# Attention with a quantised feed-forward on one core: the first value product of a group moves from behind four scores to behind three

## The chip, the core and the metric

The kernel runs on one NeuronCore of a Trainium2 chip. The metric is the device time in microseconds (us) of one execution, lower is better. The engines of the core work at the same time and meet through semaphores: PE is the matrix engine (TensorE), DVE the vector engine, ACT the scalar engine, POOL GpSimd, and SP issues most of the transfers. An instruction can wait for a semaphore to reach a count, and what stands behind it on its engine then waits too.

## The reference

Four batches of 1024 tokens with 128 features go through a layer norm. Its result feeds an attention with 16 heads of size 8 and, in parallel, a feed-forward layer whose inputs and weights are rounded to blocks of a 4-bit format. Both are added to the input:

```python
xn = _layernorm(x, axis=-1)
x = x + attention(xn, W_qkv, b_qkv, W_out, b_out) + ffn(xn, w_gate, w_up, w_down)

att = einsum('bthd,bshd->bhts', q, k) / sqrt(8)        # 16 heads, 1024 x 1024
att_v = einsum('bhts,bshd->bthd', softmax(att), v)
```

Everything is float32. The exponentials of the softmax need the maximum of each row of `att` ahead of them.

## The kernel before

The attention is cut into 16 groups, numbered 0 to 15, of four heads each (a batch has four groups). A group is worked in 16 steps `s`; a step takes 128 keys by 512 queries for the four heads. The loops over groups and steps are written out in each engine's own program, so the order of the work on an engine is the order in the code, and no scheduler changes it.

Four kinds of work make up the steady part of a group:

- **Row scores** (`row_scores`, L1095, PE): scores with the queries on the partitions, from which the row maxima of a later stretch are taken. One *reading* covers 1024 keys: two matmuls of 512 columns into one of two buffers, `mxbank[n % 2]`. A step computes two readings, as four parts `k` = 0 to 3: parts 0 and 1 fill the reading with an even number `n`, parts 2 and 3 the odd one. Parts 0 and 2 wait (`max_read`) until DVE has done the reading before the last, whose buffer they write over.
- **Maxima** (`maxima`, L763, DVE): one reduction over 1024 columns for each reading, waiting (`max_psum`) for its second matmul. In step `s` = 0 of a group PE computes readings 8 and 9 of the group's second half, in step 1 readings 10 and 11, in step 2 readings 12 and 13, in step 3 readings 14 and 15. Between readings 12 and 13 of these, DVE takes the block maxima of the feed-forward of a later group (`h_maxima`, L719), in groups 0 to 13 only.
- **Scores and exponentials** (`scores`, L1130, PE; `exps`, L961, ACT): keys on the partitions, 512 queries. PE writes a score into one of three banks in turn, and a score waits (`probs_ready`) until ACT has read the score three places before it.
- **Values** (`weigh`, L1173, PE): the exponentials of a step times the values, summed over a half group's steps in one bank, `obank`. Four matmuls, one for each head, each 32 output rows; the sums of the last step of a group are copied out by ACT (`evacuate`, L981) before the next group's first product may write.

A row score and a score of the same part stand side by side and run at the same time on different rows of the matrix engine, so "a pair" below is both. In most steps the product of the step before is split into two pieces of 256 columns: pairs 0 and 1, first piece, pairs 2 and 3, second piece. In step 0 those pieces belong to the last step of the group before. The first product of a group cannot stand behind pairs 0 and 1 of step 1, since the sums of the group before are being copied out then, so both of its pieces stand behind pair 3.

In step `LATE` and later of the last group another function orders the work; there a product is one piece of 512 columns (`whole=True`). In steps 3, 7 and 11 a feed-forward job stands at the step's end on PE and ACT (`ffn_job`, L1145 and L1150).

Of the kernel before, what the change touches and what calls it, by code (L numbers as in the profile page):

```python
# [66 lines left out]
def wait(eng, sem, value):  # L67

    if not (isinstance(value, int) and value <= 0):
        eng.wait_ge(sem, value)  # L70


def entry(s, j):

    return s * HG + j + sum(t < s for t in JOB_STEPS)


def build(nc, x, wqkv, bqk_in, bv_in, wout, bout, wgate, wup, wdown, out):
# [10 lines left out]
    with ExitStack() as ctx:  # L89
# [122 lines left out]
        def ring(G, e):  # L212

            at = e - entry(LATE, 0)
            if G < GROUPS - 1 or at < 0:
                return bank[(G * ENTRIES + e) % 3]
            if at % 4 == 3:
                return mxbank[1][:, 512:1024]
            return bank[(G * ENTRIES + entry(LATE, 0) + at % 4) % 3]
# [13 lines left out]
        def order(G, s):  # L233
            return LATE_ORDER if G == GROUPS - 1 and s >= LATE else ORDER
# [771 lines left out]
        def _(pe):  # L1006
# [94 lines left out]
            def maxima_step(G, par, s, last, parts):  # L1101

                if s < STEPS - LEAD:
                    row_scores(G, par, 1, s + LEAD - BT, parts)
                elif not last:
                    if s == STEPS - LEAD and parts[0] == 0:
                        pe.wait_ge(stacks_in, (G + 2) * (16 * STACK_DMAS))
                    k = s - (STEPS - LEAD)
                    row_scores(G + 1, 1 - par, k // BT, k % BT, parts)

            def ring_wait(G, e):

                at = e - entry(LATE, 0)
                if G == GROUPS - 1 and at == 3:
                    pe.wait_ge(max_read, GROUPS * 32)
                elif G == GROUPS - 1 and at > 3:
                    pe.wait_ge(probs_ready, G * ENTRIES + e - 3)
                else:  # L1120
                    wait(pe, probs_ready, G * ENTRIES + e - 2)

            def scores(G, par, s, js):

                half, st = s // BT, s % BT
                for j in js:
                    e = entry(s, j)
                    ring_wait(G, e)
                    p, i = order(G, s)[j] % 2, order(G, s)[j] // 2
                    nc.tensor.matmul(ring(G, e)[:, :],  # L1130
                                     kst[64 * p:64 * p + SROWS, par, st // CT, i, st % CT * P:(st % CT + 1) * P],
                                     qst[64 * p:64 * p + SROWS, par, half, i, :],
                                     start=True, stop=True).then_inc(score_psum, 1)

            def ffn_job(G, par, s, tiles):


                e, n = entry(s, HG), JOB_STEPS.index(s)
                dst = ring(G, e)
                if n == 0:  # L1140
                    pe.wait_ge(hq_ready, tiles)
                ring_wait(G, e)
                if n < 2:
                    for j, (f0, rows) in enumerate(FT):
                        m = nc.tensor.transpose(dst[0:rows, j * P:(j + 1) * P],  # L1145
                                                hq[:, 2 * par + n, f0:f0 + rows], ident[:, :])
                else:
                    for t in range(2):
                        for j, (f0, rows) in enumerate(FT):
                            m = nc.tensor.matmul(dst[:, t * P:(t + 1) * P], hqT[0:rows, t, j * P:(j + 1) * P],  # L1150
                                                 wdT[0:rows, j, :], start=(j == 0), stop=(j == 2))
                m.then_inc(score_psum, 1)

            def weigh(G, par, s, part, whole=False):

                half, st = s // BT, s % BT

                at = 1 if half == 0 or G == GROUPS - 1 else 0
                fresh = st == 0 and (half == 0 or G == GROUPS - 1)
                if part == 0:  # L1160
                    if s == 0:
                        pe.wait_ge(vg_ready, G + 1)
                    if G == 0 and s == 0:
                        pe.wait_ge(wt_copied, 7)
                    if s == 0:
                        wait(pe, o_evac, G)
                    elif fresh:
                        pe.wait_ge(o_evac, GROUPS)
                    pe.wait_ge(probs_ready, G * ENTRIES + (entry(s, HG - 1) + 1))
                cols = slice(0, 512) if whole else slice(part * 256, (part + 1) * 256)  # L1170
                for k in range(HG):
                    i = 2 * (st * HG + k) + at
                    m = nc.tensor.matmul(obank[32 * k:32 * k + 32, cols],  # L1173
                                         v_g[:, par, i:i + 2, :].rearrange("p a b -> p (a b)"),
                                         probs[:, slot(G, s), k, cols], start=(fresh and part == 0),
                                         stop=(st == BT - 1), skip_group_check=True)
                if part == 1 or whole:
                    m.then_inc(pv_done, 1)
# [42 lines left out]
            def late_step(G, par, s):  # L1221

                if s == BT + 3:
                    spread_denominators(0)
                scores(G, par, s, (0, 1))
                if s == LATE:

                    scores(G, par, s, (2, 3))
                    project_units(s)
                elif s % BT == 2:  # L1230

                    scores(G, par, s, (2, 3))
                    project_units(s)
                    weigh(G, par, s - 2, 0, whole=True)
                else:
                    weigh(G, par, s - 2, 0, whole=True)
                    scores(G, par, s, (2, 3))
                    project_units(s)
                if s == STEPS - 1:
                    weigh(G, par, s - 1, 0, whole=True)  # L1240

            def group(G, par, first, last, tiles):
                for s in range(STEPS):
                    if s % BT == 0:
                        pe.wait_ge(qrow_in, (G * 2 + s // BT + 1) * 32)

                    if last and s >= LATE:
                        late_step(G, par, s)
                    for part in range(0 if last and s >= LATE else 2):
                        for k in (2 * part, 2 * part + 1):  # L1250
                            maxima_step(G, par, s, last, (k,))
                            scores(G, par, s, (k,))
                        if s == 1:

                            for piece in range(2 * part):
                                weigh(G, par, s - 1, piece)
                        elif s > 0:
                            weigh(G, par, s - 1, part)
                        elif not first:
                            weigh(G - 1, 1 - par, STEPS - 1, part)  # L1260
                    if s in JOB_STEPS:
                        ffn_job(G, par, s, tiles)
                if last:
                    weigh(G, par, STEPS - 1, 0, whole=True)
                    project(CHUNKS - 2, (2, 3))
# [7 lines left out]
            turn_down()  # L1273
            pe.wait_ge(ones_in, 64)
            group(0, 0, True, False, 1)
            for G in range(1, GROUPS):
                group(G, G % 2, False, G == GROUPS - 1, G + 1)
# [5 lines left out]
def slot(G, s):  # L1283

    return s % PSLOTS
# [34 lines left out]
```

## Time and profile before

| | |
|---|---|
| median of 3 runs | 781.7 us (781.61 to 783.32) |
| the profiled execution | 782.88 us |
| its span in the trace | 781.1 us |
| PE busy | 724.4 us, 93% of the span |
| DVE busy | 723.0 us, 93% |
| ACT busy | 641.1 us, 82% |
| POOL busy | 330.3 us, 42% |

The span is the time from the first to the last instruction of the trace; the execution is 1.78 us longer. PE and DVE are both at 93%, so shares alone don't tell which of the two an edit will meet. The groups repeat: from group 1 to group 13 the trace shows the same picture every 39.1 us, shifted, and rows of one group stand for all of them.

### The profile page before, as it was taken

The page shows a single profiled execution, that of the slowest core. Times are in us where ns is not written, and L with a number is a line of the kernel's source. Part 1 is how long each engine was busy: PE and PEld are TensorE (multiplying, and loading weights), DVE is VectorE, ACT ScalarE, POOL GpSimd, SP SyncE. Part 2 cuts the span into 40 slices and gives each one's busy share as a digit, 9 for nine tenths or more (in the row PEclk, how much of TensorE's full clock was granted, in tenths as well). Part 3 has the DMA queues.
Part 4 walks back from the last instruction along what each step waited for, and adds up shares of the span by engine and source line. Part 5 has one row for each costly group of instructions (what it writes and reads, how often), then busy time and mean ns, then how long its engine had stood idle before and what let it go on. Part 6 is the DMA issues. An engine that isn't in the chain of part 4 may idle for free.

```text
span 781.1 us, 16943 instructions
## 1 busy us (share of the span) xinstructions
PE 724.4 (93%) x6721; PEld 236.0 (30%) x6721; DVE 723.0 (93%) x829; ACT 641.1 (82%) x1224; POOL 330.3 (42%) x451
## 2 busy tenths in 40 slices
PE   2788868999999999999999999999999999999997
PEld 1455521232323232323232323232323232323243
DVE  7997989899999999999999999999999999999953
ACT  2775720699999999999999999999999999999983
POOL 2000048264646464646464646464646464645100
PEclk9899985699999999999999999999999999999999
DMA  5255430203030302030203230303032302030331
GB/s 155 77 151 186 144 130 3 41 3 69 6 69 5 69 6 68 7 68 5 68 5 69 59 69 4 70 5 68 6 69 59 69 5 69 5 69 5 83 98 55
DMA packets 52815, 44.37 MB, mean 57 GB/s; under 512 B 20064, under 2 KB 41840, under 8 KB 52736
## 3 DMA queue, kind: packets, MB, share of 16 engines
q1 hardware_dynamic: 52736, 43.29, 22.4%
q8 instruction: 53, 0.87, 0.5%
q14 instruction: 26, 0.21, 0.1%
HBM read 20.14 MB, written 23.09 MB: 55 GB/s over the span
## 4 chain that ended last, share of the span: by engine, by line
PE 55%; DVE 38%; SPq 2%; DMA 2%; ACT 2%; issue 1%; ACTq 0%; DVEq 0%
DVE mx L763 29%; PE obank L1173 23%; PE mxbank L1095 22%; PE bank L1150 3%; PE bank L1145 2%; SPq L314 2%; DVE amax_h L719 2%; PE bank L1130 1%; DMA stacks_dram<-qk_p 1%; PE mxbank L1208 1%; PE mxbank L1061 1%; DVE late L697 1%; DVE stats L588 1%; PE mxbank L1063 1%; DVE h_all L712 1%
## 5 line engine op out<-in xcount | busy, mean ns | idle before, releaser
L763 DVE TENSOR_REDUCE mx<-mxbank 128x1 f32<-128x1024 f32 x512 | 586.6, 1210 | 18.4 <-PE mxbank L1095 17.2
L961 ACT ACTIVATE probs<-bank 128x512 f32<-128x512 f32 x1013 | 547.3, 598 | 26.0 <-PE bank L1130 16.9
L1095 PE MATMUL mxbank<-kst,qst 48*128 48x512 bf16 x1024 | 319.2, 393 | 21.0 <-DVE mx L763 19.0
L1173 PE MATMUL obank<-probs,v_g 128*32 128x256 f32 (+1 forms) x4000 | 322.4, 397 | 0.0
L1130 PE MATMUL bank<-qst,kst 51*128 51x512 bf16 x1013 | 308.1, 384 | 0.9 <-ACT probs L961 0.8
L1173 PEld LDWEIGHTS obank<-probs,v_g 128*32 128x32 f32 x4000 | 80.7, 108 | 203.2 <-issue 115.6
L1095 PEld LDWEIGHTS mxbank<-kst,qst 48*128 48x128 bf16 x1024 | 57.2, 94 | 233.6 <-DVE mx L763 186.5
L539 POOL TENSOR_TENSOR mrow<-mxT,zero 128x32 bf16<-128x32 f32 x32 | 8.0, 251 | 244.9 <-DVE mxT L771 244.9
L443 POOL TENSOR_SCALAR late<-late 128x704 f32<-128x704 f32 x96 | 72.5, 778 | 2.7
L1130 PEld LDWEIGHTS bank<-qst,kst 51*128 51x128 bf16 x1013 | 57.9, 94 | 16.1 <-ACT probs L961 14.9
L449 POOL TENSOR_SCALAR amax_h<-amax_h 128x44 f32<-128x44 f32 x16 | 5.8, 363 | 91.4 <-DVE amax_h L719 90.2
L1061 PE MATMUL mxbank<-wguT,late 128*128 128x352 f32 x64 | 27.4, 512 | 3.7 <-ACT late L917 3.5
L923 ACT ACTIVATE probs<-mxbank 128x352 f32<-128x352 f32 x32 | 14.1, 459 | 18.4 <-PE mxbank L1063 18.3
L467 POOL TENSOR_TENSOR late<-late 128x704 f32<-128x704 f32 x16 | 26.9, 1680 | 1.3
L484 POOL TENSOR_TENSOR late<-late 128x704 f32<-128x704 f32 x16 | 26.9, 1679 | 1.3
L469 POOL TENSOR_TENSOR late<-late 128x704 f32<-128x704 f32 x16 | 26.9, 1678 | 1.3
L486 POOL TENSOR_TENSOR late<-late 128x704 f32<-128x704 f32 x16 | 26.8, 1676 | 1.3
L868 ACT ACTIVATE wdT<-obank 128x128 f32<-128x128 f32 (+1 forms) x3 | 0.6, 274 | 32.0 <-PE obank L1024 32.0
L440 POOL TENSOR_SCALAR late<-late 128x704 f32<-128x704 f32 x32 | 24.7, 772 | 2.4
L1150 PE MATMUL bank<-wdT,wguT 128*128 128x128 f32 (+1 forms) x192 | 25.6, 283 | 0.0
L1063 PE MATMUL mxbank<-wguT,late 128*128 128x352 f32 x64 | 25.4, 480 | 0.0
L530 POOL COPY v_g<-v_all 128x288 f32<-128x288 f32 x16 | 7.2, 451 | 41.3 <-PE obank L1173 41.3
(124 smaller groups left out, 526.1 us busy)
## 6 DMA issues: line engine op xcount, KB each, us to landing
stacks_dram<-qk_p SPq DMA_DIRECT2D x96, 128.0 KB
qst<-stacks_dram SPq DMA_DIRECT2D x32, 192.0 KB, 3.7
kst<-stacks_dram SPq DMA_DIRECT2D x32, 192.0 KB, 4.4
o_dram<-o_e SPq DMA_DIRECT2D x15, 256.0 KB, 3.2
o_dram<-o_e SPq DMA_DIRECT2D x15, 224.0 KB, 3.5
x_all<-in_x SPq DMA_DIRECT2D x4, 512.0 KB, 6.0
out_y<-h_all SPq DMA_DIRECT2D x7, 256.0 KB, 3.3
rowmax_dram<-mrow SPq DMA_DIRECT2D x96, 8.0 KB
```

The lines of the kernel that those rows point to most:

```text
L443: return nc.gpsimd.tensor_scalar(t, t, 1.0, by, ALU.mult, ALU.add)
L467: nc.gpsimd.tensor_tensor(h_a, h_a, h_4, ALU.subtract).then_inc(h_step, 1)
L469: nc.gpsimd.tensor_tensor(h_4, h_4, h_2, ALU.subtract).then_inc(h_step, 1)
L484: nc.gpsimd.tensor_tensor(h_2, h_2, h_4, ALU.add).then_inc(h_step, 1)
L763: nc.vector.tensor_reduce(mx[:, half, col:col + 1], mxbank[n % 2][:, :], AX_X, ALU.max).then_inc(max_read, 1)
L961: nc.scalar.activation(probs[:, slot(G, s), order(G, s)[j], :], ring(G, e)[:, :], ACT.Exp, scale=SCALE).then_inc(probs_ready, 1)
L1061: nc.tensor.matmul(mxbank[k % 2][:, 0:FF], xqT[:, c % 2, k * P:(k + 1) * P], wguT[:, 0, 0:FF], start=True, stop=True)
L1063: nc.tensor.matmul(mxbank[k % 2][:, 512:512 + FF], xqT[:, c % 2, k * P:(k + 1) * P], wguT[:, 1, 0:FF], start=True, stop=True).then_inc(gat ...
L1095: m = nc.tensor.matmul(mxbank[n % 2][:, s * 512:(s + 1) * 512], qst[64 * p:64 * p + KROWS, par, half, i, t * P:(t + 1) * P], kst[64 * p:64 ...
L1130: nc.tensor.matmul(ring(G, e)[:, :], kst[64 * p:64 * p + SROWS, par, st // CT, i, st % CT * P:(st % CT + 1) * P], qst[64 * p:64 * p + SROW ...
L1150: m = nc.tensor.matmul(dst[:, t * P:(t + 1) * P], hqT[0:rows, t, j * P:(j + 1) * P], wdT[0:rows, j, :], start=(j == 0), stop=(j == 2))
L1173: m = nc.tensor.matmul(obank[32 * k:32 * k + 32, cols], v_g[:, par, i:i + 2, :].rearrange("p a b -> p (a b)"), probs[:, slot(G, s), k, col ...
```

## The change

It concerns the program of PE alone. In step 1 of each group the first value product (that of step 0) moves from behind pair 3 to behind pair 2, ahead of pair 3, and is one piece of 512 columns in place of two pieces of 256.

```diff
                         for k in (2 * part, 2 * part + 1):
                             maxima_step(G, par, s, last, (k,))
                             scores(G, par, s, (k,))
+                            if s == 1 and k == 2:
+                                weigh(G, par, 0, 0, whole=True)
                         if s == 1:
-                            for piece in range(2 * part):
-                                weigh(G, par, s - 1, piece)
-                        elif s > 0:
+                            continue
+                        if s > 0:
                             weigh(G, par, s - 1, part)
                         elif not first:
                             weigh(G - 1, 1 - par, STEPS - 1, part)
```

The order on PE in step 1 of group 1 (the other groups read alike; `mxbank` is a row score, `bank` a score, `obank` a product, a product of one head counts once), with - for the order before and + for the order now:

```order
 L1095 MATMUL mxbank<-kst,qst 128x512 [waits max_read]
 L1130 MATMUL bank<-qst,kst 128x512 [waits probs_ready]
-L1095 MATMUL mxbank<-kst,qst 128x512
-L1130 MATMUL bank<-qst,kst 128x512 [waits probs_ready]
-L1173 MATMUL obank<-probs,v_g 32x256 [waits probs_ready,o_evac,vg_ready]
-L1173 MATMUL obank<-probs,v_g 32x256 x7
+L1173 MATMUL obank<-probs,v_g 32x512 [waits probs_ready,o_evac,vg_ready]
+L1173 MATMUL obank<-probs,v_g 32x512 x3
+L1095 MATMUL mxbank<-kst,qst 128x512
+L1130 MATMUL bank<-qst,kst 128x512 [waits probs_ready]
 L1095 MATMUL mxbank<-kst,qst 128x512 [waits max_read]
 L1130 MATMUL bank<-qst,kst 128x512 [waits probs_ready]
```

The first two rows are pair 2 of step 1, the last two pair 0 of step 2. Pair 3, which fills the second half of reading 11, went from ahead of the product to behind it; eight matmuls of 256 columns became four of 512.

The order on DVE from one group's first stretch into its second, the same before and now:

```order
L763 TENSOR_REDUCE mx<-mxbank 128x1 [waits max_psum] x13
L719 TENSOR_REDUCE amax_h<-h_all 128x44 [waits hq_ready]
L763 TENSOR_REDUCE mx<-mxbank 128x1 [waits max_psum] x3
L771 STREAM_TRANSPOSE mxT<-mx 128x32 [waits mrow_ready,max_read]
L763 TENSOR_REDUCE mx<-mxbank 128x1 [waits max_psum] x13
```

Readings 11 and 12 are the last two of the first thirteen, and the block maxima stand ahead of readings 13 to 15. Nothing moved there, nor on ACT, POOL and SP.

## Rows read from the trace of the kernel before

**Rows 1.** The page: span, and busy time, share and instructions of each engine.

```profile
span 781.1 us, 16943 instructions
PE 724.4 (93%) x6721; PEld 236.0 (30%) x6721; DVE 723.0 (93%) x829; ACT 641.1 (82%) x1224; POOL 330.3 (42%) x451
```

**Rows 2.** Chain of waits, group 1's start: start us, us, what held the end.

```profile
185.11 0.39 PE mxbank L1095
...
185.91 1.00 PE obank L1173 x16
...
187.48 1.22 DVE mx L763
...
190.69 0.39 PE mxbank L1095
```

**Rows 3.** Time line of DVE, same place: start us, us, line, operation, [idle before].

```profile
184.97 2.34 DVE L763 TENSOR_REDUCE mx<-mxbank 128x1 f32<-128x1024 f32 x2
187.48 1.22 DVE L763 TENSOR_REDUCE mx<-mxbank 128x1 f32<-128x1024 f32 x1 [0.17 <-PE mxbank L1095]
188.62 0.88 DVE L719 TENSOR_REDUCE amax_h<-h_all 128x44 f32<-128x704 f32 x1
189.42 3.47 DVE L763 TENSOR_REDUCE mx<-mxbank 128x1 f32<-128x1024 f32 x3
```

**Rows 4.** Time line of PE, same place.

```profile
183.20 0.38 PE L1130 MATMUL bank<-qst,kst 51*128 51x512 bf16 x1
183.51 0.64 PE L1173 MATMUL obank<-probs,v_g 128*32 128x256 f32 x8
184.08 0.39 PE L1095 MATMUL mxbank<-kst,qst 48*128 48x512 bf16 x1
...
185.11 0.39 PE L1095 MATMUL mxbank<-kst,qst 48*128 48x512 bf16 x1 [0.43 <-DVE mx L763]
...
185.34 0.38 PE L1095 MATMUL mxbank<-kst,qst 48*128 48x512 bf16 x1
185.52 0.39 PE L1130 MATMUL bank<-qst,kst 51*128 51x512 bf16 x1
185.84 1.07 PE L1173 MATMUL obank<-probs,v_g 128*32 128x256 f32 x16
186.84 0.39 PE L1095 MATMUL mxbank<-kst,qst 48*128 48x512 bf16 x1
...
187.07 0.38 PE L1095 MATMUL mxbank<-kst,qst 48*128 48x512 bf16 x1
...
187.95 0.39 PE L1095 MATMUL mxbank<-kst,qst 48*128 48x512 bf16 x1
...
190.69 0.39 PE L1095 MATMUL mxbank<-kst,qst 48*128 48x512 bf16 x1 [0.46 <-DVE mx L763]
```

**Rows 5.** Time line of ACT, same place.

```profile
184.37 0.60 ACT L981 ACTIVATE o_e<-obank 128x512 f32<-128x512 f32 x1
184.85 2.09 ACT L961 ACTIVATE probs<-bank 128x512 f32<-128x512 f32 x4
187.28 3.30 ACT L961 ACTIVATE probs<-bank 128x512 f32<-128x512 f32 x6 [0.34 <-PE bank L1130]
```

**Rows 6.** Time line of PE, the last group: a product in one piece.

```profile
742.50 1.07 PE L1173 MATMUL obank<-probs,v_g 128*32 128x512 f32 x8
743.50 0.39 PE L1130 MATMUL bank<-qst,kst 51*128 51x512 bf16 x1
```

**Rows 7.** Busy time in a stretch: us, engines' busy us (instructions), clock, DMA.

```profile
185.00:224.10 39.10, 38.17 (x402) 10.89 (x402) 38.06 (x39) 36.04 (x69) 20.05 (x28) 1.00 0.17 38
```

**Rows 8.** Time line of DVE: reading 12 of groups 0, 13 and 14.

```profile
148.39 1.22 DVE L763 TENSOR_REDUCE mx<-mxbank 128x1 f32<-128x1024 f32 x1 [1.58 <-PE mxbank L1095]
...
656.60 1.22 DVE L763 TENSOR_REDUCE mx<-mxbank 128x1 f32<-128x1024 f32 x1 [0.17 <-PE mxbank L1095]
...
695.70 4.61 DVE L763 TENSOR_REDUCE mx<-mxbank 128x1 f32<-128x1024 f32 x4 [0.17 <-PE mxbank L1095]
```

## The prediction

> **What bounds the kernel now.** I read the page first: PE and DVE are both busy 93% of 781.1 us [rows 1]. Two engines that full can take turns as the bound, so the shares decide nothing, and I went to the chain of waits where the change acts: the start of a group. From 185.11 to 190.69 us the chain goes PE, DVE, PE [rows 2]: PE starts pair 2 of step 1 when DVE lets it, runs the product and pairs 0 and 1 of step 2; then DVE holds the end through reading 12, the block maxima and reading 13; and PE starts pair 2 of step 3 (reading 15) only at 190.69, after 0.46 us of idling for DVE [rows 4]. So in this stretch each engine feeds the other, and what makes DVE late there makes PE late.
>
> Next I read DVE's own line. Its two reductions at 184.97 are readings 10 and 11: 2.34 us for two that last about 1.20 each means that the second started 1.14 after the first, at 186.11 [rows 3]. Back to back, reading 12 would have started at 187.25; it started at 187.48, 0.03 after the end of its second row score (187.07 plus 0.38) [rows 3, 4]. DVE loses 0.23 us there (0.17 of it appears as idle, as neighbouring spans overlap a little). Then 1.14 to the block maxima at 188.62, 0.80 to reading 13 at 189.42, and 190.56 for the end of that step of DVE, with PE's pair at 190.69, 0.13 later. Everything of this stretch thus hangs on when reading 12 starts, and reading 12 cannot start before 11 is done.
>
> The data of reading 11 were no concern: PE finished them at 185.34 plus 0.38, or 185.72, and DVE came for them at 186.11 [rows 3, 4]. That is 0.39 us of slack for pair 3.
>
> **The change part by part.** It puts the product into that slack.
>
> *Where the product starts.* Pair 2 starts at 185.11 as before, since DVE's reading 9 releases it. A product followed a pair's start after 0.31 (183.20 to 183.51) [rows 4], so the moved one starts at 185.42. Its waits are over by then: ACT began to copy out the old sums at 184.37 and started the next exponential at 184.85, the copy ending at 184.97 [rows 5]; the exponentials of step 0 stand ahead of that copy on ACT, so they are done too. I cost the wait at nothing; the cover is 0.45 us (184.97 to 185.42), and an ACT later than that would add the excess once a group. Queued behind the product are pair 3 and step 2.
>
> *What it costs.* A one-piece product took 1.00 from its start to the next matmul's (742.50 to 743.50) [rows 6]; the sixteen half-width instructions that it replaces also took 1.00 (185.84 to 186.84) [rows 4]. The granted clock is 1.00 in this group, the 2.4 GHz level [rows 7], and a row score or score lasts the same 0.39 in both places [rows 4, 6]. So the new form is worth nothing by itself. As a lower bound I take the slope between eight and sixteen of the old instructions, 1.00 less 0.57 (183.51 to 184.08), doubled: 0.86. I take 1.00, the row of the very instruction.
>
> *What the move costs.* Pair 3 now starts at 186.42 in place of 185.34, its row score ends at 186.80, and DVE starts reading 11 at 186.83. It was free at 186.11: 0.72 late. Reading 12 then starts at 187.97 in place of 187.48. The 0.72 shrinks to **0.49**, because the 0.23 that DVE used to wait for reading 12 is gone: its second row score starts at 186.87 (186.42 plus two pairs of 0.225, the distance of 186.84 and 187.07 being 0.23), so its data are there at 187.25, ahead of DVE.
>
> *What PE gains.* Pair 3's score used to wait for ACT (185.52 against the row score's 185.34) [rows 4]; behind the product it no longer does. With that, step 2 starts at 186.65 in place of 186.84. These 0.19 us go unused: pair 2 of step 2 writes over reading 11's buffer and waits until 187.97 plus 0.13, 188.10, in place of 187.95 [rows 4]. On ACT the last exponential of step 1 is some 0.4 late; it ends near 187.4, about when the product of step 1 wants it (187.4), and ACT idled 0.34 here anyway [rows 5], so I cost it at nothing. Without that cover it would be at most 0.1.
>
> *Where the 0.49 goes.* DVE: block maxima 189.11, reading 13 189.91, done 191.05; PE: pair 2 of step 3 at 191.18 in place of 190.69. Both are now late by the same 0.49, and from there the next group's pattern follows unchanged, since neither engine can make up what both have lost. PE's stall there should grow from 0.46 to about 0.8.
>
> *The sum.* The 0.17 before reading 12 stands in each of groups 1 to 15, as in 656.60 for group 13 and 695.70 for group 14 [rows 8]; thirteen groups (1 to 13) have the block maxima. 13 times 0.49 is 6.4. In groups 14 and 15 no block maxima stand between readings 12 and 13, so DVE is 0.80 further ahead of PE; the loss lies between PE's own 0.15 (188.10 against 187.95) and 0.49. In group 0 DVE waits 1.58 for reading 12 [rows 8], so a late reading 11 falls mostly into idle time: between 0 and 0.49. I take 0.25 for each of the three, the middle. Together 6.4 plus 0.75: **7.1 us**. The profiled execution took 782.88 us, so it would become 790.0; the median of the runs is 1.18 lower than that execution, so I predict **788.8 us**. A measurement of this kernel can tell about 0.3% (2.3 us) from no change; this is 0.9%.
>
> **The rivals.**
>
> *A cheaper product.* If a run of long instructions cost 0.86 in place of 1.00, reading 12 would be late by 0.35: 13 times 0.35 plus 0.5 is 5.1 us, 786.8. For it speaks only that half the instructions go; against it, two rows at 1.00 each [rows 4, 6]. The Trainium skill, TensorEngine Tiling (Array Packing), section Instruction Overhead, says that each matmul carries about 60 cycles of overhead: by that rule, as an estimate, eight fewer would save 0.2 us and leave a loss of some 4.3 us. The trace disagrees with the rule here: halving the count left 1.00 us as it was.
>
> *The loss is given back.* If PE's wait at reading 15 vanished for some other reason (DVE reordered by its other waits), PE would carry only its 0.15 at pair 2 of step 2: 15 times 0.15 is 2.3 us, 784.0. The 0.46 stall of today [rows 4] speaks against it: PE has no slack at that place.
>
> *Faster.* Were reading 11's row score not held by the product, only PE's shorter path would remain: reading 12's data 0.20 earlier, DVE's 0.23 filled, 15 times 0.2 or 3.0 us gained, 778.7. It decides at 186.11: pair 3's data would have to be there by then, so the product would have to last no more than 0.28 (186.11 less 0.03, less the row score's 0.38, less its start at 185.42). No row of a product is near it. The Trainium skill, TensorE: Matmul & The Clock Gate, Part 3, The mechanism, says that matmuls start and end in program order; by that rule pair 3 cannot pass the product, and the trace agrees, with each pair of rows 4 starting behind the product ahead of it.
>
> *Costlier.* If the 0.23 before reading 12 stays (step 2's pairs held by something new, ACT's late exponential say), the whole 0.72 is lost in each of 15 groups: 10.8 us, 792.5. Step 2's row scores wait only for DVE's reading 10, which is done at 186.11, so I see no holder.
>
> **How the numbers follow.** Forecast as worked out (0.4 to 0.6 in a group) 0.79; cheaper product 0.04; given back 0.07; faster 0.04; costlier 0.06. The time is that of the forecast. The range runs from 785.0 to 791.5: it takes in the forecast with its three open groups at either end and the cheaper product, and leaves out the other three, 0.17. Slower by over 0.3% means over 784.1: forecast, cheaper, costlier and half of given back, 0.92. Within 0.3%: the other half, 0.04. Faster: 0.04.
>
> **What would show it.** In the new trace: the product directly behind pair 2, its next matmul 1.00 later; DVE idle about 0.7 ahead of reading 11 and none ahead of 12; block maxima about 0.5 later after a group's start than now; PE's stall at reading 15 near 0.8; a period of 39.6 us from group to group in place of 39.1 (656.60 less 187.48, over twelve groups) [rows 3, 8]. I am wrong if DVE has no such idle, if the period stays at 39.1, or if PE's stall before pair 2 of step 1 grows because ACT's copy comes late.

## The result and the profile after

The changed kernel takes 789.16 us (median of 5 runs, 787.74 to 789.59) against 782.07 us of the kernel before (5 runs): a ratio of 1.0083, 95% interval 1.0067 to 1.0098. That is 7.1 us slower; 788.8 had been forecast.

The page (span; busy time, share and instructions of each engine) shows the same work in a longer span: PE 722.9 us, DVE 722.6, each within 1.5 us of before, in 787.7 us where it was 781.1 [rows 1].

```profile
span 787.7 us, 16687 instructions
PE 722.9 (92%) x6593; PEld 232.1 (29%) x6593; DVE 722.6 (92%) x829; ACT 641.1 (81%) x1224; POOL 331.1 (42%) x451
```

So the loss is idle time. DVE's time line in group 1 and at the same place of groups 2, 13 and 14 (start us, us, line, operation, idle before):

```profile
179.85 5.74 DVE L763 TENSOR_REDUCE mx<-mxbank 128x1 f32<-128x1024 f32 x5
186.25 2.35 DVE L763 TENSOR_REDUCE mx<-mxbank 128x1 f32<-128x1024 f32 x2 [0.67 <-PE mxbank L1095]
188.52 0.88 DVE L719 TENSOR_REDUCE amax_h<-h_all 128x44 f32<-128x704 f32 x1
189.32 3.48 DVE L763 TENSOR_REDUCE mx<-mxbank 128x1 f32<-128x1024 f32 x3
...
225.84 2.35 DVE L763 TENSOR_REDUCE mx<-mxbank 128x1 f32<-128x1024 f32 x2 [0.67 <-PE mxbank L1095]
...
661.29 2.35 DVE L763 TENSOR_REDUCE mx<-mxbank 128x1 f32<-128x1024 f32 x2 [0.67 <-PE mxbank L1095]
...
700.88 5.75 DVE L763 TENSOR_REDUCE mx<-mxbank 128x1 f32<-128x1024 f32 x5 [0.67 <-PE mxbank L1095]
```

DVE now waits 0.67 us for PE ahead of reading 11, and no more ahead of reading 12, where it waited 0.17 [rows 3]. From group 1 to group 2 it is 225.84 less 186.25, or 39.59 us; before, it was 39.09.

The chain of waits through the same place (start us, us, what held the end), and PE's time line:

```profile
184.51 0.39 PE mxbank L1095
184.90 0.99 PE obank L1173 x8
185.90 0.33 PE mxbank L1095
186.25 2.35 DVE mx L763 x2
188.61 0.79 DVE amax_h L719
189.40 1.14 DVE mx L763
190.59 0.39 PE mxbank L1095
```

```profile
184.51 0.39 PE L1095 MATMUL mxbank<-kst,qst 48*128 48x512 bf16 x1 [0.43 <-DVE mx L763]
...
184.83 1.06 PE L1173 MATMUL obank<-probs,v_g 128*32 128x512 f32 x8
185.83 0.39 PE L1095 MATMUL mxbank<-kst,qst 48*128 48x512 bf16 x1
...
186.94 0.64 PE L1173 MATMUL obank<-probs,v_g 128*32 128x256 f32 x8 [0.28 <-ACT probs L961]
187.53 0.39 PE L1095 MATMUL mxbank<-kst,qst 48*128 48x512 bf16 x1
...
190.59 0.39 PE L1095 MATMUL mxbank<-kst,qst 48*128 48x512 bf16 x1 [0.75 <-DVE mx L763]
```

Before, the chain went from pair 2 through the product and pairs 0 and 1 of step 2 to one reading, 12, and the block maxima [rows 2]; now it goes through pair 2, the product and pair 3's row score (185.83) to *two* readings, 11 and 12, one after the other. From pair 2 of step 1 to pair 2 of step 3 it is 6.08 us (184.51 to 190.59), before 5.58 [rows 4]: 0.50 more. PE's stall at the end of it grew from 0.46 to 0.75.

Where the 7.1 us lie can be read off PE's starts at the same instructions of the two executions. The kernel before (first pair of group 0, pair 2 of step 1 of groups 14 and 15, the feed-forward job of step 3 of group 15):

```profile
140.29 0.60 PE L1095 MATMUL mxbank<-kst,qst 48*128 48x512 bf16 x1
...
693.32 0.39 PE L1095 MATMUL mxbank<-kst,qst 48*128 48x512 bf16 x1 [0.43 <-DVE mx L763]
...
731.78 0.39 PE L1095 MATMUL mxbank<-kst,qst 48*128 48x512 bf16 x1 [0.43 <-DVE mx L763]
...
737.94 0.55 PE L1145 MATMUL bank<-ident,hq 128*128 128x128 f32 x3
```

The changed kernel:

```profile
139.48 0.60 PE L1095 MATMUL mxbank<-kst,qst 48*128 48x512 bf16 x1
...
699.14 0.39 PE L1095 MATMUL mxbank<-kst,qst 48*128 48x512 bf16 x1 [0.42 <-DVE mx L763]
...
737.83 0.39 PE L1095 MATMUL mxbank<-kst,qst 48*128 48x512 bf16 x1 [0.43 <-DVE mx L763]
...
744.22 0.55 PE L1145 MATMUL bank<-ident,hq 128*128 128x128 f32 x3
```

| place | after less before, us | added since the row above |
|---|---|---|
| start of group 0 | -0.81 | (scatter of the stage ahead, untouched by the change) |
| group 1, pair 2 of step 1 | -0.60 | 0.21 (group 0) |
| group 14, the same | +5.82 | 6.42 (groups 1 to 13: 0.494 each) |
| group 15, the same | +6.05 | 0.23 (group 14) |
| group 15, job of step 3 | +6.28 | 0.23 (group 15) |

Together 7.09 us. That the medians differ by the same 7.1 is luck in the last digit: their interval is 5.2 to 7.7 us.

### The profile page after: what moved, and what is told of

It reads as the page before. It is cut to its first block, busy times and chain, and to the rows that moved or that the text cites. A ratio compares the mean times of both kernels' runs of the same rounds, so it can differ in the third digit from the quotient of the medians.

```text
span 787.7 us, 16687 instructions
## 1 busy us (share of the span) xinstructions
PE 722.9 (92%) x6593; PEld 232.1 (29%) x6593; DVE 722.6 (92%) x829; ACT 641.1 (81%) x1224; POOL 331.1 (42%) x451
## 4 chain that ended last, share of the span: by engine, by line
PE 53%; DVE 40%; DMA 2%; SPq 2%; ACT 2%; issue 1%; ACTq 0%; DVEq 0%
DVE mx L763 31%; PE obank L1173 23%; PE mxbank L1095 21%; PE bank L1150 3%; PE bank L1145 2%; SPq L314 2%; DVE amax_h L719 2%; DMA stacks_dram<-qk_p 1%; PE mxbank L1208 1%; PE bank L1130 1%; DVE late L697 1%; DVE stats L588 1%; PE mxbank L1061 1%; DVE h_all L712 1%; PE mxbank L1063 1%
## 5 line engine op out<-in xcount | busy, mean ns | idle before, releaser
L1173 PEld LDWEIGHTS obank<-probs,v_g 128*32 128x32 f32 x3872 | 76.3, 108 | 205.5 <-issue 114.3
```

Of the source, the lines that this page charges most:

```text
L1173: m = nc.tensor.matmul(obank[32 * k:32 * k + 32, cols], v_g[:, par, i:i + 2, :].rearrange("p a b -> p (a b)"), probs[:, slot(G, s), k, col ...
```

## The experiments

The theory: DVE's maxima and PE feed each other at the start of a group, and the moved product makes the data of reading 11 late; what counts is when pair 3's row score ends and how much work DVE has behind it. The rivals: the one-piece form costs; or the late score of pair 3 costs, through ACT; or, in the end, that DVE at 92% is simply full. The period from group to group (start of the same reduction in groups 1 and 2) is the sharp measure, since the start of group 0 scatters by up to 2 us from trace to trace (138.15 to 140.29 us), with the same code ahead of it. Each run stands beside runs of the kernel before on the same chip (medians 781.69, 782.24 and 781.46).

### Form and place apart

The first run has the new form at the old place:

```diff
                         if s == 1:
-                            for piece in range(2 * part):
-                                weigh(G, par, s - 1, piece)
+                            if part == 1:
+                                weigh(G, par, s - 1, 0, whole=True)
```

> The first product of a group as one piece of 512 columns, but left behind pair 3 where it was. Theory (the cost is the place: reading 11's second row score stands behind the product): DVE idles no longer than before ahead of reading 12, the period from group to group stays at 39.09 us, time as before, 781 to 783. Rival (the one-piece form costs): period 39.6, about 789.

The second has the old form at the new place, a diff against the changed kernel:

```diff
                             if s == 1 and k == 2:
-                                weigh(G, par, 0, 0, whole=True)
+                                weigh(G, par, 0, 0)
+                                weigh(G, par, 0, 1)
```

> The first product behind pair 2, but in its two old pieces of 256 columns. Theory: the same as the change, since sixteen short and eight long instructions both take 1.00 us: DVE idles 0.67 ahead of reading 11, period 39.6, about 789. Rival (form): 39.1, about 782.

The form alone: 781.83 us, ratio 0.9998 (0.9988 to 1.0009). DVE's line of it, reading 12 of groups 1 and 2:

```profile
186.37 1.23 DVE L763 TENSOR_REDUCE mx<-mxbank 128x1 f32<-128x1024 f32 x1 [0.16 <-PE mxbank L1095]
...
225.46 1.23 DVE L763 TENSOR_REDUCE mx<-mxbank 128x1 f32<-128x1024 f32 x1 [0.16 <-PE mxbank L1095]
```

The place alone: 788.86 us, ratio 1.0089 (1.0074 to 1.0104), readings 11 and 12:

```profile
185.58 2.36 DVE L763 TENSOR_REDUCE mx<-mxbank 128x1 f32<-128x1024 f32 x2 [0.67 <-PE mxbank L1095]
...
225.18 2.36 DVE L763 TENSOR_REDUCE mx<-mxbank 128x1 f32<-128x1024 f32 x2 [0.67 <-PE mxbank L1095]
```

Periods 39.09 and 39.60, the wait of 0.67 with the place and not with the form. The form is worth nothing; the cost is the place. The rival of the form falls.

### Row score or score

Pair 3 has two halves, and the product now stands ahead of both. These two runs put one half back ahead of it, against the changed kernel:

```diff
                             maxima_step(G, par, s, last, (k,))
+                            if s == 1 and k == 3:
+                                weigh(G, par, 0, 0, whole=True)
                             scores(G, par, s, (k,))
-                            if s == 1 and k == 2:
-                                weigh(G, par, 0, 0, whole=True)
```

> As the change, but pair 3 is split: its row score (which fills reading 11) stands ahead of the product, only its score behind it. Theory (DVE's late reading 11 is the whole cost): reading 11 starts without a wait, the period falls to 39.0 to 39.1, time 779 to 782.5. Rival (the late score and the late exponential on ACT cost, or PE's wait for ACT at the next product, 0.28 in the changed kernel's trace): the period stays near 39.6, about 789.

```diff
+                            if s == 1 and k == 3:
+                                scores(G, par, s, (k,))
+                                weigh(G, par, 0, 0, whole=True)
+                                maxima_step(G, par, s, last, (k,))
+                            else:
+                                maxima_step(G, par, s, last, (k,))
+                                scores(G, par, s, (k,))
-                            if s == 1 and k == 2:
-                                weigh(G, par, 0, 0, whole=True)
```

> The other half: pair 3's score stands ahead of the product and its row score behind it. Theory: the score waits for ACT until 185.52 (group 1, clock of the kernel before), the product runs from 185.83 to 186.83, the row score ends at 187.21 and reading 11 starts at 187.25, 1.14 late; after the 0.23 that DVE waited for reading 12 anyway, 0.9 remains: period 40.0, 793 to 795. Rival (late score and exponential): period 39.1, about 782.

With the row score ahead: DVE's reading 12 of groups 0, 1 and 2, and PE's one stall for ACT:

```profile
147.02 1.23 DVE L763 TENSOR_REDUCE mx<-mxbank 128x1 f32<-128x1024 f32 x1 [1.88 <-PE mxbank L1095]
...
187.79 1.23 DVE L763 TENSOR_REDUCE mx<-mxbank 128x1 f32<-128x1024 f32 x1 [0.18 <-PE mxbank L1095]
...
226.91 1.23 DVE L763 TENSOR_REDUCE mx<-mxbank 128x1 f32<-128x1024 f32 x1 [0.18 <-PE mxbank L1095]
```

```profile
188.01 0.64 PE L1173 MATMUL obank<-probs,v_g 128*32 128x256 f32 x8 [0.25 <-ACT probs L961]
```

With the score ahead, readings 11 and 12 of groups 1 and 2:

```profile
185.83 2.36 DVE L763 TENSOR_REDUCE mx<-mxbank 128x1 f32<-128x1024 f32 x2 [1.07 <-PE mxbank L1095]
...
225.83 2.36 DVE L763 TENSOR_REDUCE mx<-mxbank 128x1 f32<-128x1024 f32 x2 [1.07 <-PE mxbank L1095]
```

The periods decide: 39.12 with the row score ahead, although PE still waits 0.25 for ACT, nearly as in the changed kernel (0.28), and 40.00 with the score ahead and no wait for ACT at the product behind pairs 0 and 1 of step 2. For the groups with block maxima, which make these periods, the rival of the late score falls in both; for the last two see below. The second run took 795.85 us (ratio 1.0176, 1.0161 to 1.0191), 0.9 above the 793 to 795 expected.

The first took 784.26 us (1.0031, 1.0019 to 1.0043), above the 779 to 782.5 that I expected: with a period of 39.12 the thirteen groups add 0.4 us, not 2.6. Its trace puts 1.7 us into group 0: from reading 12 of group 0 to that of group 1 it is 187.79 less 147.02, or 40.77, where the kernel before has 39.09 [rows 3, 8]. There the granted clock stayed at the lower level (1.2 GHz) longer. A further run left group 0 in the old order, a diff against that run:

```diff
-                            if s == 1 and k == 3:
+                            if s == 1 and k == 3 and not first:
                                 weigh(G, par, 0, 0, whole=True)
                             scores(G, par, s, (k,))
+                            if s == 1 and k == 3 and first:
+                                weigh(G, par, 0, 0)
+                                weigh(G, par, 0, 1)
```

> The run with pair 3's row score ahead of the product, but group 0 left in the order of the kernel before. That run was 2.6 us slower than the kernel before although its period was 39.12; its trace shows 1.7 of it in group 0, where the granted clock stayed at the lower level longer (0.70 against 0.76 from 140 to 160 us). If the new order of group 0 does that: 782 to 783. If the clock's delay is chance or comes from elsewhere: 784 or more.

It took 782.75 us (1.0016, 1.0007 to 1.0026). The stretch from 140 to 160 us (busy us of PE, PEld, DVE, ACT and POOL, then the granted clock), of the run with the new order in group 0 and of the one without:

```profile
140.00:160.00 20.00, 19.22 (x143) 4.03 (x140) 16.15 (x16) 15.33 (x30) 5.52 (x10) 0.70 0.02 3
```

```profile
140.00:160.00 20.00, 19.16 (x161) 4.74 (x159) 17.07 (x17) 16.95 (x33) 5.53 (x10) 0.77 0.10 14
```

0.70 against 0.77, although group 0 of the first run had begun 1.6 us earlier (138.62 against 140.22), and the excess over the kernel before fell from 2.6 to 1.3 us. So about half of the first run's excess was a matter of group 0. Why the clock rose later there these runs don't tell: the run with the score ahead splits pair 3 too, and its granted clock was 0.84 in the same stretch.

Half of the 1.3 us that stay are the late exponential after all. PE in group 14 of this run (pair 2 of step 1, the product behind pairs 0 and 1 of step 2), then the latter in the kernel before:

```profile
693.44 0.39 PE L1095 MATMUL mxbank<-kst,qst 48*128 48x512 bf16 x1 [0.43 <-DVE mx L763]
...
696.04 0.64 PE L1173 MATMUL obank<-probs,v_g 128*32 128x256 f32 x8 [0.25 <-ACT probs L961]
```

```profile
695.59 0.64 PE L1173 MATMUL obank<-probs,v_g 128*32 128x256 f32 x8
```

The product starts 2.60 us behind pair 2, before 2.27 (693.32 to 695.59), as PE waits for ACT. In groups 1 to 13 the same wait falls into PE's stall ahead of reading 15 (0.46 us in the kernel before [rows 4]). Groups 14 and 15 have no block maxima and no such stall, and from the last transposition of the maxima of one group to that of the next each takes 0.32 to 0.34 longer than in the kernel before, 0.66 together. So the late score costs nothing where PE waits for DVE anyway, and 0.33 us where it does not. The other groups add 0.2, and the rest lies within the interval of 0.5 to 2.0 us.

### A dose

Half the product ahead of pair 3, against the changed kernel:

```diff
-                                weigh(G, par, 0, 0, whole=True)
+                                weigh(G, par, 0, 0)
                         if s == 1:
+                            if part == 1:
+                                weigh(G, par, 0, 1)
                             continue
```

> The product in two pieces of 256, one behind pair 2 and one behind pair 3. Theory: pair 3 starts 0.57 after the product, at 185.99, reading 11 at 186.40 in place of 186.11; of these 0.29 late 0.23 are taken by the wait for reading 12: period 39.15, 782 to 783.5. Rival (any product ahead of pair 3 costs its share, half of 0.5): 39.34, about 785.5.

And the whole product one place further ahead:

```diff
-                            if s == 1 and k == 2:
+                            if s == 1 and k == 1:
```

> The one-piece product one place further ahead, behind pair 1, so ahead of pairs 2 and 3. It waits there for ACT's copy (184.97), runs from 185.04 to 186.04; pair 3's row score ends at 186.65 and reading 11 starts at 186.68, 0.57 late, of which 0.34 remains. Theory (the time at which reading 11's data come sets the cost, not the distance of the move): period 39.43, 785.5 to 787, less than the change. Rival (the further ahead, the more scores are late on ACT, the dearer): over 39.6, over 789.

Half: 783.82 us, ratio 1.0019 (1.0008 to 1.0030), 0.3 above the span of times expected; readings 11 and 12 of groups 1 and 2:

```profile
184.57 2.36 DVE L763 TENSOR_REDUCE mx<-mxbank 128x1 f32<-128x1024 f32 x2 [0.24 <-PE mxbank L1095]
...
223.74 2.35 DVE L763 TENSOR_REDUCE mx<-mxbank 128x1 f32<-128x1024 f32 x2 [0.24 <-PE mxbank L1095]
```

Behind pair 1: 786.91 us, ratio 1.0062 (1.0046 to 1.0077); DVE, and PE's wait for ACT's copy:

```profile
186.82 2.36 DVE L763 TENSOR_REDUCE mx<-mxbank 128x1 f32<-128x1024 f32 x2 [0.52 <-PE mxbank L1095]
...
226.28 2.36 DVE L763 TENSOR_REDUCE mx<-mxbank 128x1 f32<-128x1024 f32 x2 [0.53 <-PE mxbank L1095]
```

```profile
185.18 1.06 PE L1173 MATMUL obank<-probs,v_g 128*32 128x512 f32 x8 [0.39 <-ACT o_e L981]
```

| product stands | DVE idle ahead of reading 11 | period | expected |
|---|---|---|---|
| behind pair 3 (kernel before) | 0 | 39.09 | |
| half behind pair 2, half behind pair 3 | 0.24 | 39.17 | 39.15 |
| behind pair 1 | 0.52 | 39.46 | 39.43 |
| behind pair 2 (the change) | 0.67 | 39.59 | 39.6 |
| behind pair 2 and pair 3's score | 1.07 | 40.00 | 40.0 |

The period goes with DVE's idle time and not with the distance of the move: moved further, the product costs less, though PE itself waits for ACT there.

### Other work for DVE

If the hole on DVE is the cost, work that has to be done anyway can fill it. The block maxima moved from between readings 12 and 13 to between 10 and 11, on the kernel before and on the changed one:

```diff
-                maxima(G, 1, 2 * (LEAD - BT), 13)
+                maxima(G, 1, 2 * (LEAD - BT), 11)
                 if G + 2 < GROUPS:
                     h_maxima(G + 2)
-                maxima(G, 1, 13, 16)
+                maxima(G, 1, 11, 16)
```

> The kernel before with one line moved on DVE: the block maxima (0.80 us) stand between readings 10 and 11 in place of between 12 and 13. Theory: reading 11 starts at 186.91 (group 1, clock of the kernel before), 12 at 188.05 without a wait, 13 at 189.19, PE's pair for reading 15 at about 190.47 in place of 190.69: period 38.86 to 38.9, 778.5 to 779.5. Rival (DVE's waits here are not on the path of the end): 39.09, 782.

> The changed kernel with the same line moved: DVE now has 0.80 us of other work just where it waited 0.67 for reading 11. Theory: reading 11 starts at 186.91, its data (186.80) are there, and everything is as in the run before this one: period 38.86 to 38.9, 778.5 to 779.5; the whole cost of the change is gone though PE's order is that of the change. Rival (the cost is on PE or ACT: the product's place, the late exponential, PE's wait for ACT at the next product): the 0.5 a group stays, period 39.4, about 786.

On the kernel before: 777.54 us, ratio 0.9936 (0.9921 to 0.9951). On the changed kernel: 778.37 us, ratio 0.9951 (0.9934 to 0.9967). DVE's block maxima of groups 1 and 2, first of the kernel before with the line moved, then of the changed kernel with it:

```profile
184.17 0.88 DVE L719 TENSOR_REDUCE amax_h<-h_all 128x44 f32<-128x704 f32 x1
...
223.01 0.88 DVE L719 TENSOR_REDUCE amax_h<-h_all 128x44 f32<-128x704 f32 x1
```

```profile
184.25 0.88 DVE L719 TENSOR_REDUCE amax_h<-h_all 128x44 f32<-128x704 f32 x1
185.04 5.74 DVE L763 TENSOR_REDUCE mx<-mxbank 128x1 f32<-128x1024 f32 x5
...
223.08 0.87 DVE L719 TENSOR_REDUCE amax_h<-h_all 128x44 f32<-128x704 f32 x1
```

Periods 38.84 and 38.83: with PE in the order of the change, the 0.5 of a group is gone, because reading 11 follows the block maxima without a wait. That is the strongest case for the theory, as PE's and ACT's orders are those of the changed kernel. The first time lies 1.0 us below the span that I expected, the second 0.1. Of the 4.7 us that the first gains on the kernel before, the thirteen periods explain 3.3; its profiled execution started its groups 2.0 us earlier than that of the kernel before, which is within the scatter of these starts, but that this makes up the rest is not shown.

Then the block maxima taken to a place where DVE waits in any case, behind the second transposition of the maxima (0.76 us idle there for the feed-forward job of step 11), for three groups ahead. Group 0 takes those of group 2 as well, between readings 10 and 11. The gap in the kernel before, group 1:

```profile
212.74 13.66 DVE L763 TENSOR_REDUCE mx<-mxbank 128x1 f32<-128x1024 f32 x12 [0.76 <-PE mxbank L1095]
```

The edit:

```diff
-                maxima(G, 1, 2 * (LEAD - BT), 13)
-                if G + 2 < GROUPS:
-                    h_maxima(G + 2)
-                maxima(G, 1, 13, 16)
+                maxima(G, 1, 2 * (LEAD - BT), 11)
+                if first:
+                    h_maxima(2)
+                maxima(G, 1, 11, 16)
...
                     turn_maxima(G + 1, 0)
+                    if G + 3 < GROUPS:
+                        h_maxima(G + 3)
                     maxima(G + 1, 1, 0, 2 * (LEAD - BT))
```

> The kernel before with the block maxima taken out of the group's start altogether: from group 0 on those of three groups ahead stand behind the second transposition of the maxima, where DVE waits 0.75 for PE's feed-forward job of step 11. Theory: the start of a group then runs as in group 14 of the kernel before, which has no block maxima and takes 38.45 (695.70 to 734.15); 0.80 of work into 0.75 of idle time adds 0.05: period 38.5, 13 times 0.6 less, 773.5 to 775.5. Rival (DVE, busy 93%, is the bound, so its work costs the same wherever it stands): 39.09, or 38.84 as with the first place tried, 777.5 to 782.

> The same on the changed kernel. Theory: DVE loses 0.67 ahead of reading 11 with nothing to put there, PE takes part of the loss: period as from group 14 to group 15 of the changed kernel, 38.69, plus 0.05: 38.75, 777 to 778.5, so the product's place costs 0.24 a group again, half of what it costs with the block maxima behind it. Rival (with the block maxima gone the product's place is free): as the run before this one, 773.5 to 775.5.

On the kernel before: **774.70 us**, ratio 0.9909 (0.9894 to 0.9924), the fastest of all. DVE at readings 12 to 15 of groups 1 and 2:

```profile
185.26 4.62 DVE L763 TENSOR_REDUCE mx<-mxbank 128x1 f32<-128x1024 f32 x4 [0.17 <-PE mxbank L1097]
...
223.83 4.62 DVE L763 TENSOR_REDUCE mx<-mxbank 128x1 f32<-128x1024 f32 x4 [0.17 <-PE mxbank L1097]
```

On the changed kernel: 778.81 us, ratio 0.9955 (0.9937 to 0.9973), readings 11 to 15:

```profile
186.68 5.75 DVE L763 TENSOR_REDUCE mx<-mxbank 128x1 f32<-128x1024 f32 x5 [0.67 <-PE mxbank L1097]
...
225.48 5.75 DVE L763 TENSOR_REDUCE mx<-mxbank 128x1 f32<-128x1024 f32 x5 [0.67 <-PE mxbank L1097]
```

Periods 38.57 and 38.80. The same instruction of 0.80 us at three places gives 39.09, 38.84 and 38.57, so DVE is not simply full: where its work stands decides. The product's place costs 0.23 here, as in groups 14 and 15 of the changed kernel, which have no block maxima at that place either. The second time lies 0.3 above what I expected, its period 0.05 above.

## Why the prediction was right

The direction and the size came out of one chain of sums at one place, and the runs bear out its terms, all but the fifth below; in the fourth part of the agreement is luck:

- *The product costs 1.00 in either form.* Shown: 184.83 to 185.83 in the changed kernel, and the form alone moved nothing (0.9998). The Trainium skill's fixed overhead for each matmul (TensorEngine Tiling (Array Packing), Instruction Overhead) does not show here; halving the count gained nothing. (The prediction counted eight fewer by the trace's records; the program's matmuls go from eight to four, so that the Trainium skill's figure gives, as an estimate, 0.1 to 0.2 us.)
- *Reading 11 comes 0.72 late, and 0.49 of it remains.* Shown: idle 0.67 ahead of reading 11, none ahead of 12, and 0.494 a group over thirteen groups.
- *Both engines carry it on.* Shown by the period and by the run in which other work fills DVE's hole and the 0.5 goes.
- *0.25 for each of groups 0, 14 and 15.* Values inside open ranges, and closer than the working earned: measured 0.21, 0.23 and 0.23. For groups 14 and 15 the middle of the stated 0.15 to 0.49 would have been 0.32. For group 0 the working used costs at the higher clock, while its product stands at a granted clock of 0.50 and takes 1.86 us (144.16 to 146.02). DVE has 0.80 less to do in groups 14 and 15, so part of its lateness meets slack; that the block maxima make this difference is shown by the last run above, where without them the place costs 0.23 in every group. In these groups ACT's late exponential holds PE just as long as DVE's reading 11 does (pair 2 of step 2 of group 14 starts at 702.16, and reading 11 lets it go at 702.15), so the runs do not tell the two apart there.
- *ACT's late exponential costs nothing, or 0.1 without cover.* This step missed PE's wait: I set the end of that exponential beside the old start of step 1's product and not the new, earlier one. PE waits 0.28 for it (186.94). It was covered all the same, since pair 2 of step 2 (187.53) could not have started before DVE's reading 11 was done (186.25 and 1.14, plus the 0.13 between a reading's end and the pair); the cover was of about the same length, with nothing to spare. The price without cover was off as well: up to 0.1 in the prediction, 0.33 in groups 14 and 15 of the run with the row score ahead.
- *PE's stall grows to about 0.8.* Measured 0.75.

Of the rivals, the cheaper product, the faster order and the given-back loss need a hole on DVE that is smaller than 0.67 or a PE with slack at reading 15; neither is in the trace. The costlier one would show as a wait ahead of reading 12, and there is none.

## What to carry to other kernels

Where two engines at over 90% feed each other through two buffers, an instruction moved on one costs what it makes the other wait, less the waits that this removes further on: write down the start of each hand-over across the place and look for the slack of each (0.39 us here) before putting 1.00 us into it. Ask of a product that may stand at several places which of the instructions behind it another engine is waiting for. And look for the idle gaps of the fuller engine: work of 0.80 us, moved from a place on the path into a gap of 0.76, gave 0.9%, about as much as the reordering of the other engine cost (0.8%). And a wait that costs nothing in thirteen groups can cost in the two where its cover is missing.

## What had not been expected

The start of the groups scatters from trace to trace with the same code ahead of it: the first pair of group 0 stood at 140.29 and 139.48 us in the two profiles above. And a reorder of a few matmuls in group 0, where the clock is still at its 1.2 GHz level, went with 0.70 in place of 0.77 mean granted clock over 20 us and with about 1.3 us of the total time.
